# A transformer block with routed experts: the experts' PSUM bank joins the ring of the smaller work, and ScalarE's copies go last in a step

**Trace summary.** How to read it: one execution, slowest core, us unless ns; L and a number is a source line. 1 busy time by engine, 2 the same in 40 slices (tenths; PEclk the granted TensorE clock), 3 DMA queues, 4 the chain that set the end, 5 groups by cost and what they waited for, 6 DMA issues and landing times.

```text
span 973.4 us, 18680 instructions
## 1 busy us (share of the span) xinstructions
PE 730.4 (75%) x5729; PEld 532.5 (55%) x5729; DVE 686.5 (71%) x1894; ACT 625.8 (64%) x1631; POOL 574.6 (59%) x787
## 2 busy tenths in 40 slices
PE   2578687777577688886896878887886799879580
PEld 1455454444344466665665656654665677678580
DVE  3487867776977578788886777888785887465551
ACT  3499868987598678776885777766785576220110
POOL 5457546645588665454876777636965478317413
PEclk8599999898899799998998999898997999789785
DMA  3812202100131225432443443432534355779851
GB/s 92 257 54 67 66 16 52 50 28 28 52 128 44 71 78 158 123 118 63 134 150 109 116 135 115 124 96 71 162 127 125 102 172 172 249 215 289 283 186 40
DMA packets 95447, 114.78 MB, mean 118 GB/s; under 512 B 11076, under 2 KB 62839, under 8 KB 95351
## 3 DMA queue, kind: packets, MB, share of 16 engines
q1 hardware_dynamic: 88086, 103.65, 34.7%
q0 software_dynamic: 4096, 8.40, 2.7%
q10 hardware_dynamic: 3168, 1.57, 0.5%
HBM read 89.39 MB, written 24.71 MB: 117 GB/s over the span
## 4 chain that ended last, share of the span: by engine, by line
PE 40%; DVE 19%; ACT 12%; issue 10%; POOL 9%; DMA 6%; SPq 3%; ACTq 0%; POOLq 0%; DVEq 0%; PEldq 0%
PE tbank L1135 8%; PE misc L1150 8%; ACT ering L824 6%; DVE modt L876 5%; PE sbank L1216 5%; PE moebank L1202 5%; PE moebank L1189 5%; ACT tring L745 4%; POOL ering L612 3%; DVE nmax L935 3%; PE misc L1163 2%; POOL w2f L685 2%; DVE w2f L955 2%; POOL slot_in L675 2%; DMA w2f<-slot_out,sidx 2%
## 5 line engine op out<-in xcount | busy, mean ns | idle before, releaser
L612 POOL TENSOR_TENSOR ering<-ering,rden 128x512 f32<-128x512 f32 (+3 forms) x512 | 355.4, 720 | 262.8 <-DVE rden L863 261.1
L935 DVE TENSOR_REDUCE nmax<-sbank 128x1 f32<-128x512 f32 (+3 forms) x512 | 236.7, 484 | 127.4 <-PE sbank L1218 123.7
L824 ACT ACTIVATE ering<-sbank,nmax 128x512 f32<-128x512 f32 (+3 forms) x512 | 267.2, 535 | 70.8 <-DVE nmax L935 69.2
L745 ACT ACTIVATE tring<-tbank,hb,hs 128x512 f32<-128x512 f32 (+1 forms) x384 | 271.7, 710 | 55.6 <-PE tbank L1135 51.0
L1135 PE MATMUL tbank<-ident,ering 128*128 128x128 f32 x1280 | 223.3, 292 | 48.7 <-DVE modt L876 38.3
L876 DVE SCALAR_TENSOR_TENSOR modt<-tring,ha,tbank 128x512 f32<-128x512 f32 (+1 forms) x384 | 247.5, 646 | 1.8 <-DMA slot_in<-modt 1.8
L1216 PE MATMUL sbank<-kstack,qstack 128*128 128x512 bf16 (+3 forms) x512 | 149.8, 319 | 109.6 <-ACT ering L824 90.2
L1135 PEld LDWEIGHTS tbank<-ident,ering 128*128 128x128 f32 x1280 | 147.8, 150 | 91.2 <-issue 37.4
L1216 PEld LDWEIGHTS sbank<-kstack,qstack 128*128 128x128 bf16 x512 | 52.0, 102 | 188.1 <-ACT ering L824 133.0
L824 ACT ACTIVATION_READ_ACCUMULATOR ering<-sbank,nmax 128x1 f32 x512 | 109.6, 214 | 0.0
L1218 PE MATMUL sbank<-causal,identb 128*128 128x128 bf16 x512 | 103.6, 229 | 0.0
(11 more groups left out here) (173 smaller groups left out, 825.1 us busy)
## 6 DMA issues: line engine op xcount, KB each, us to landing
wt<-w_folded SPq DMA_DIRECT2D x80, 320.0 KB, 3.5
wt<-L_ffn_W_pack SPq DMA_DIRECT2D x80, 258.0 KB, 2.8
qstack<-q_scratch SPq DMA_DIRECT2D x192, 32.0 KB
ering<-w_folded SPq DMA_DIRECT2D x19, 320.0 KB, 5.0
xg<-slot_in SPq DMA_DIRECT2D x21, 256.0 KB, 3.5
slot_out<-yb SPq DMA_DIRECT2D x21, 256.0 KB, 4.0
ering<-L_ffn_W_pack SPq DMA_DIRECT2D x19, 258.0 KB, 4.1
q_scratch<-qpart SPq DMA_DIRECT2D x24, 128.0 KB
```

What stands on the lines that cost most here:

```text
L612: g.tensor_tensor(e, e, rden[:, n % ERING, i:i + 1].to_broadcast([P, w]), ALU.mult).then_inc(s_prob, 1)
L745: a.activation(tring[:, m % TRING, 0:w], tbank[:, c, 0:w], ACT.Tanh, bias=hb[:, n % H:n % H + 1], scale=hs[:, n % H:n % H + 1]).then_inc(s ...
L824: a.activation(ering[:, n % ERING, P_OFF[q]:P_OFF[q] + w], sbank[:, (CHUNKS * n + Q_BANK[i]) % 2, Q_COL[i]:Q_COL[i] + w], ACT.Exp, bias=nm ...
L935: v.tensor_reduce(nmax[:, n % ERING, i:i + 1], sbank[:, (CHUNKS * n + Q_BANK[i]) % 2, Q_COL[i]:Q_COL[i] + w], AX.X, ALU.max, negate=True). ...
```

**Timings so far.**

| | us |
|---|---|
| median of 3 runs | 977.85 |
| profiled execution | 976.04 |
| its span | 973.4 |
| TensorE matmuls busy | 730.4 (75%) |
| VectorE busy | 686.5 (71%) |
| ScalarE busy | 625.8 (64%) |
| GpSimd busy | 574.6 (59%) |
| chain that ended last | TensorE 40%, VectorE 19%, ScalarE 12%, issue 10%, GpSimd 9%, DMA 6% |

**Computes.**

```python
q, k, v = split_into_heads(x @ W_attn + b_attn)          # 8 x 16 heads x 512 x 8
att = einsum('bhqd,bhkd->bhqk', q, k) / sqrt(8)          # causal mask
probs = softmax(att)
fire = sigmoid(softplus(steepness) * (probs - 0.1 * abs(threshold)))
mod = probs * (fire + sigmoid(leak) * (1 - fire))
mod = mod / (sum(mod) + 1e-8)
x = layernorm(x + (mod @ v) @ W_proj + b_proj)
t = x @ W_in + b_in
route = top-2 of softmax(t @ W_gate + b_gate), renormalised
mid = relu(t @ W1[e] + b1[e])                            # 128 -> 512
eout = mid @ W2[e] + b2[e]                               # 512 -> 128
x = layernorm(x + (sum_e route[e] * eout[e]) @ W_out + b_out)
```

**Patch.** There is no bank for the experts alone any more: `misc` has three banks, and a table gives each use (projection, transpose, `up`, `down`, folding) a start step, a number of steps that it holds its bank, and the free bank. `place` moves a use by a step where its step already starts another use or where all three banks are held. The wait ahead of a use is for the reader of the bank's previous use, whichever that is. The relu of a tile comes one step after its `up` (before: two steps in the first two units), the `down` at least three steps after, the keep one step after that. The spacing of the second unit's tiles goes from 5.5 to 5 steps and of the third unit's scatters from 3 to 2 steps, so that the third unit's tiles can start some 14 steps earlier. Late tiles take two of the transposes' banks in turn for `down`. On ScalarE, the copies out of `misc` (`pv`, `yT`, `t1T`, `xt`, `xT`, q, k, v) now stand behind the tanh and the exponential of their step.

```diff
+SBANKS, TBANKS, RBANKS = 2, 3, 3
-SCATTER_EVERY = [3, 3, 3, 2, 1]
+SCATTER_EVERY = [3, 3, 2, 2, 1]
-TILE_EVERY = [5.5, 5.5, 3, 2, 2]
+TILE_EVERY = [5.5, 5, 3, 2, 2]
...
+USES = [(-9, 1, "vec", 0), (-8, 1, "xT", 0), (-7, 1, "q", 0), (-6, 1, "k", 0), (-5, 1, "v", 0),
+        (2, 1, "wiT", 0), (3, 2, "wgf", 0)]
+for b in range(B):
+    o = STEPS * b
+    if b:
+        USES += [(o + XT_AT, 2, "xT", b), (o + Q_AT, 2, "q", b), (o + K_AT, 2, "k", b), (o + V_AT, 2, "v", b)]
+    USES += [(o + at, 5, f"pv{g}", b) for g, at in enumerate(PV_AT)] + [(o + at, 2, f"yt{g}", b) for g, at in enumerate(YT_AT)]
...
+def place(step, name, which, back=False):
+
+    while step in TAKEN or max(BUSY[step], BUSY[step + 1]) >= RBANKS:
+        step += -1 if back else 1
+    TAKEN.add(step)
+    BUSY.update((step, step + 1))
+    USES.append((step, 2, name, which))
+    return step
+
+
+for e in range(E):
+    FOLD_AT.append(place(6 if not e else max(6 + 6 * e, FOLD2_AT[-1] + 1), "turn", e))
+    FOLD2_AT.append(place(FOLD_AT[-1] + 2, "fold", e))
...
-        ats.append(t0 if not j else ats[0] + int(TILE_EVERY[u] * j) if ats[-1] < LATE_AT else ats[-1] + 2)
+        at = t0 if not j else int(ats[0] + TILE_EVERY[u] * j) if ats[-1] < LATE_AT else ats[-1] + 2
+        if j and at < LATE_AT:
+            at = max(at, ats[-1] + 3, downs[-1] - 1)
+        if j % XG == 0:
+            XTS.append((place(at - 3, "xt", (u, j // XG), back=(at >= LATE_AT)), u, j // XG))
+            at = max(at, XTS[-1][0] + 2)
+        if at < LATE_AT:
+            at = place(at, "up", (u, j))
+            downs.append(place(at + 3, "down", (u, j)))
+        else:
+            downs.append(at + 4)
+        ats.append(at)
     TILE_AT.append(ats)
-def lags(at, u):
-
-    return (1, 4, 5) if at >= LATE_AT else (2, 4, 5) if TILE_EVERY[u] > 5 else (1, 2, 3)
+    DOWN_AT.append(downs)
+    RELU_AT.append([at + 1 for at in ats])
+    KEEP_AT.append([at + 1 for at in downs])
...
-        moebank = ps("moebank", [P, 512])
-        misc = ps("misc", [P, 2, 512])
+        misc = ps("misc", [P, RBANKS, 512])
...
+            n = TILE0[u] + j
+            return (tbank[:, n % 2, :] if n >= LATE_TILE else misc[:, misc_bank("down", (u, j)), :])[:, 0:C]
...
             def misc_free(name, which):
 
-                n = misc_use(name, which)
-                if n > 2:
-                    pe.wait_ge(misc_emptied[n % 2], misc_turn(name, which) - 1)
+                if PREVIOUS[name, which]:
+                    last, k = PREVIOUS[name, which]
+                    if last == "up":
+                        pe.wait_ge(s_mid, TILE0[k[0]] + k[1] + 1)
+                    elif last == "down":
+                        pe.wait_ge(s_keep, TILE0[k[0]] + k[1] + 1)
...
+                    else:
+                        pe.wait_ge(misc_emptied[misc_bank(last, k)], misc_turn(last, k))
                 return misc[:, misc_bank(name, which), :]
...
                 if n < LATE_TILE:
-                    if n:
-                        pe.wait_ge(s_keep, n)
+                    misc_free("up", (u, j))
...
+                for c in range(CHUNKS):
+                    n, r = divmod(step - TANH_LAG - T_AT[c], NT)
+                    if r == 0 and 0 <= n < HEADS:
+                        tanh(n, c)
...
                 for gr in range(NG):
                     for b in at_batch(step, PV_AT[gr] + 4):
                         misc_copy(f"pv{gr}", b, yraw[:, :])
...
-                for c in range(CHUNKS):
-                    n, r = divmod(step - TANH_LAG - T_AT[c], NT)
-                    if r == 0 and 0 <= n < HEADS:
-                        tanh(n, c)
```

More of the change, by code:

```diff
@@ L77 @@
 IDS_AT = [r + 8 for r in ROUTE_AT]
-SCATTER_EVERY = [3, 3, 3, 2, 1]
+SCATTER_EVERY = [3, 3, 2, 2, 1]
 SCATTER_AT = [[r + 9 + d * i for i in range(2 * n)] for r, d, n in zip(ROUTE_AT, SCATTER_EVERY, NU)]
-TILE_EVERY = [5.5, 5.5, 3, 2, 2]
 LATE_AT = STEPS * B + 12
-TILE_AT = []
+TILE_EVERY = [5.5, 5, 3, 2, 2]
+FOLD_AT, FOLD2_AT = [], []
+C2_AT = STEPS + 5
+USES = [(-9, 1, "vec", 0), (-8, 1, "xT", 0), (-7, 1, "q", 0), (-6, 1, "k", 0), (-5, 1, "v", 0),
[5 more added lines that the diff above has]
+    USES += [(o + at, 5, f"pv{g}", b) for g, at in enumerate(PV_AT)] + [(o + at, 2, f"yt{g}", b) for g, at in enumerate(YT_AT)]
+    USES += [(o + YOT_AT, 2, "yT", b), (o + PROJ_AT, 2, "proj", b), (o + T1T_AT, 2, "t1T", b), (o + H_AT, 2, "h", b),
+             (o + GATE_AT, 2, "gate", b)]
+USES += [(at, 2, "cnt", u) for u, at in enumerate(CNT_AT)]
+USES += [(C2_AT, 2, "turn", E), (C2_AT + 2, 9, "fold", E)]
+TAKEN = {use[0] for use in USES}
+assert len(TAKEN) == len(USES)
+BUSY = collections.Counter(at + i for at, steps, _, _ in USES for i in range(steps))
+assert max(BUSY.values()) <= RBANKS
+def place(step, name, which, back=False):
[8 more added lines that the diff above has]
+    FOLD2_AT.append(place(FOLD_AT[-1] + 2, "fold", e))
+TILE_AT, RELU_AT, DOWN_AT, KEEP_AT = [], [], [], []
+XTS = []
 for u in range(len(UNITS)):
@@ L88 @@
         t0 = max(t0, LATE_AT)
-    ats = []
+    ats, downs = [], []
     for j in range(TILES[u]):
-        ats.append(t0 if not j else ats[0] + int(TILE_EVERY[u] * j) if ats[-1] < LATE_AT else ats[-1] + 2)
+        at = t0 if not j else int(ats[0] + TILE_EVERY[u] * j) if ats[-1] < LATE_AT else ats[-1] + 2
[10 more added lines that the diff above has]
+        ats.append(at)
     TILE_AT.append(ats)
-def lags(at, u):
-    return (1, 4, 5) if at >= LATE_AT else (2, 4, 5) if TILE_EVERY[u] > 5 else (1, 2, 3)
-RELU_AT, DOWN_AT, KEEP_AT = [[[at + lags(at, u)[k] for at in TILE_AT[u]] for u in range(len(UNITS))] for k in range(3)]
+    DOWN_AT.append(downs)
+    RELU_AT.append([at + 1 for at in ats])
+    KEEP_AT.append([at + 1 for at in downs])
 LATE_TILE = sum(at < LATE_AT for ats in TILE_AT for at in ats)
+for ats in (TILE_AT, DOWN_AT):
+    flat_ats = [at for u in ats for at in u]
+    assert flat_ats == sorted(flat_ats)
+XTS.sort()
+assert [(u, g) for _, u, g in XTS] == sorted((u, g) for _, u, g in XTS)
 XLOAD_AT = [s[-1] + 1 for s in SCATTER_AT]
@@ L114 @@
 T1B_AT = [STEPS * b + 97 for b in range(B)]
-FOLD_AT = [6 + 7 * e for e in range(E)]
-C2_AT = STEPS + 6
 END = max(LN2B_AT) + 4
[L121 to L143, removed]
+USES.sort(key=lambda use: use[0])
+BANK, PREVIOUS = {}, {}
+held = [(-99, None)] * RBANKS
+for at, steps, name, which in USES:
+    free = [n for n in range(RBANKS) if held[n][0] <= at]
+    assert free, (at, name, which)
+    n = max(free, key=lambda n: (-held[n][0], n))
+    BANK[name, which], PREVIOUS[name, which] = n, held[n][1]
+    held[n] = (at + steps, (name, which))
+COUNTED = [[(name, which) for _, _, name, which in USES if BANK[name, which] == n and name not in ("up", "down", "turn", "fold", "wiT", "wgf")]
+           for n in range(RBANKS)]
+TURN = {use: i + 1 for uses in COUNTED for i, use in enumerate(uses)}
 XT_OF = [(u, g) for u in range(len(UNITS)) for g in range(GROUPS[u])]
@@ L160 @@
              for j in range(TILES[u])] for u in range(len(UNITS))]
-def misc_use(name, which):
-    return USE_NO[name, which]
 def misc_bank(name, which):
-    return USE_NO[name, which] % 2
+    return BANK[name, which]
 def misc_turn(name, which):
-    return (USE_NO[name, which] + 1) // 2
+    return TURN[name, which]
 def mod_place(n):
@@ L333, in weights, with up_bank, down_bank @@
             return ering[:, :, :].rearrange("p r n -> p (r n)")[:, start + first:start + last]
[L335 to L341, removed]
+        def up_bank(u, j):
+            n = TILE0[u] + j
+            return sbank[:, n % 2, :] if n >= LATE_TILE else misc[:, misc_bank("up", (u, j)), :]
+        def down_bank(u, j):
+            n = TILE0[u] + j
+            return (tbank[:, n % 2, :] if n >= LATE_TILE else misc[:, misc_bank("down", (u, j)), :])[:, 0:C]
         qk_dram = [nc.dram_tensor(f"{n}_scratch", (B, 3, HD, H, T), BF16).ap() for n in "qk"]
@@ L369, in build @@
         s_c2st = sem("s_c2st")
-        misc_filled = [sem(f"misc_filled{n}") for n in range(2)]
-        misc_emptied = [sem(f"misc_emptied{n}") for n in range(2)]
+        misc_filled = [sem(f"misc_filled{n}") for n in range(RBANKS)]
+        misc_emptied = [sem(f"misc_emptied{n}") for n in range(RBANKS)]
         s_q32 = sem("s_q32")
@@ L526, in _ @@
                 for e in range(E):
-                    if step == FOLD_AT[e] + 5:
+                    if step == FOLD2_AT[e] + 3:
                         sp.wait_ge(s_folded, e + 1)
@@ L767, in _ @@
                             a.dma_start(out_t[b], osb[:, :, :]).then_inc(s_out, 16)
+                if step == 2:
+                    act.wait_ge(s_wiT, 1)
+                    a.activation(wiT[:, :], misc[:, misc_bank("wiT", 0), 0:C], ACT.Copy).then_inc(s_wiT, 1)
+                for e in range(E):
+                    if step == FOLD_AT[e] + 1:
+                        act.wait_ge(s_fturn, e + 1)
+                        if e >= 2:
+                            act.wait_ge(s_fmul, e - 1)
```

(74 more changed lines are left out.)

21 lines of the change are left out of this document (12 added, 9 removed).

**Outcome.** The kernel now needs 2.4% less time.

The changed kernel takes 955.43 us (median of 4 runs, 954.04 to 956.48), the kernel before in the same comparison 978.21 us. The ratio is 0.976, with an interval of 0.974 to 0.978: 2.4% faster, 22.8 us. The forecast was 963 us.

What follows compares the result with a forecast made beforehand. In the attention the engines run in lockstep, each step limited by the order in which engines meet their waits. Gains of 13 + 3 + 2 = 18 us take 978 to 960 us, taken as 963, between 945 and 979.

Steps and rivals of the forecast that it cites:

- the experts' banks: In the attention, tiles no longer wait on the keep of the tile before, 8.9 us; some returns, so 3 us gained.
- the moved tiles: Third unit starts some 14 steps earlier, so one or two tiles leave the tail for the attention: 2 us net.
- the order on ScalarE: In the attention, tanh and exponential ahead of 64 us of ScalarE waits; a fifth comes back: 13 us.
- The ring: Shared banks in the attention end tiles' waits on the previous keep, 8.9 us, partly returning as other waits: 3 us gained.
- The tail: After the attention, one or two tiles fewer at 1.8 us of TensorE each plus equal time of steps: 2 us net.
- The three terms: Gains forecast for the attention and tail: 13 us from ScalarE's order, 3 us from tiles' keep waits, 2 us from moved tiles.
- The 3 us that the forecast took off its own sum: Whole kernel: waits of one engine tend to reappear on another, so 963 us was taken in place of 960 us.
- The way to the other side: TensorE waits for late ScalarE copies and an earlier relu: 0.5 us for some 70 copies, costing 22 us, 1000 us; slower 0.16.

**Why the prediction was right, and where it was not.**

The forecast was 963 us, faster by 15; the kernel takes 955.4 us, faster by 22.8. Direction, range and main mechanism held. The terms of the sum did not: the experts' banks were worth some 8 us more than forecast and the moved tiles some 7 us less, and that these two errors nearly cancel is luck.

**The main cause is the order on ScalarE, and that was forecast.** Its waits ahead of the copies (85.8 us over the attention) held tanh and exponentials that were ready, and TensorE then waited for a bank of scores: 86.0 us over the attention, 70.4 with the order alone changed. In the whole change this wait is 85.3 us, hardly shorter than before, because the new banks and tables lengthen it: with them and the old order it was 110.6. With this order alone, the kernel before falls to 0.9841 of its time; with the copies put back, the changed kernel rises from 0.9763 to 0.9925 of it; added to the changed paces in the old banks, the order takes 1.0050 to 0.9887. Three times 1.6%, each uncertain by some 0.4%: about 16 us of the 22.8. Where TensorE's clock stayed full, most heads repeat to a few hundredths of a us; of heads 8 to 56, those with the full clock on both sides give up 7.4 us (27 heads), 8.1 us (32) and 8.2 us (32) to this edit in the three pairs. In the sum the order stood with 13 us, a fifth of 64 us of waits: the right mechanism, a little undersized, with a fifth that no row gave. The Trainium skill's page "PSUM — Partial Sum Buffer", in its section on engine and sequencer instructions, calls the queues of ScalarE and VectorE strict FIFO; the traces agree, as the exponential of head 27 ran at 181.25 us behind a copy that had waited 0.56 us, and ahead of the copy (175.71 and 176.37 us) when it stood ahead of it in the list.

**The ring was undersized, and priced by the wrong wait: 3 us forecast, 10 to 12 us measured.** The step priced only TensorE's wait on a keep (the subtraction that empties the experts' bank), 8.9 us less some of it. With nearly the same paces and the same order, three shared banks in place of one and two take the ratio from 0.9887 to 0.9763, and in the old order from 1.0050 to 0.9925: 1.2% both times. With the third unit's slots ready equally early on both sides it is 1.0 to 1.1% (0.9865 to 0.9763, and 0.9887 to 0.9781), uncertain by 0.6 and 0.7%. TensorE's waits on a keep, 11.4 us over the attention, are gone, but they are gone (0.4 us) with the changed paces in the old banks too, in a kernel that is slower than before; so they are not what the ring gave. Half of them were one wait of 5.7 us in head 93, where the changed kernel has 6.4 us for an exponential instead: that some would return under another name was forecast. What the traces do show is VectorE waiting less for `up` and `down`: 60.0 us over the attention with the changed paces in the old banks, 40.5 with the ring, both in the old order; 61.0 and 42.0 in the new. Why is not shown. The change brings two things at once, the sharing of the banks and a table in which no two uses start in one step, while in the old banks with the changed paces 38 steps ahead of step 524 start two; no run takes them apart.

Nor do the traces place this gain. Heads 112 to 127 took 108.6 us before and 92.4 after, and 99.1 with the changed paces and order and slots as early, but the old banks. Yet five tiles fewer stand in them after (12 `up`, before 17), and part is clock, as their windows show (window, length, busy us of TensorE, its weight loads, VectorE, ScalarE and GpSimd; the third number from the end is the granted clock); before:

```profile
710.41:819.04 108.63, 90.32 (x750) 69.61 (x748) 82.26 (x229) 70.89 (x189) 69.91 (x92) 0.95 0.44 135
```

and after:

```profile
697.05:789.47 92.42, 75.10 (x651) 55.27 (x657) 77.89 (x220) 68.72 (x184) 64.44 (x86) 1.00 0.45 135
```

At an equal clock of 0.95, the changed kernel with its third unit's slots moved 4 steps nearer to their first use takes 98.1 us for these heads, with a wait of 2.9 us for the slots in them, against the 99.1 of the old banks. The slots are a small part of the whole: moving them so takes it only from 0.9763 to 0.9781, which is within the interval. The Trainium skill's page "Perfetto Trace Analysis", under "Optimization Strategy", says that the same gap repeating on the engine that should be saturated can mean that there is not enough SBUF or PSUM for the next tile, and names buffer count and tile sizes. Here the gap on the keep went by the tiles' pace alone, from 11.4 to 0.4 us, with the banks as they were, and the ring has as many banks as one and two.

**The tail went the other way.** The forecast had one or two tiles leave it, for 2 us, since the third unit starts some 14 steps earlier. Its first tile stands only 10 steps earlier (step 462, before 472), and the single start per step and the distance from `up` to `down` stretch that unit from 3 steps a tile to 4 and more, so 60 tiles lie ahead of step 524 and not 64. The tail took 165.2 us, before 154.4. The changed paces alone, in the old banks and the old order, made the kernel 0.5% slower than before, 5 us. The step that failed is that an earlier start was taken for more tiles done, without counting the starts that the table has room for.

**The three terms.** Order 1.6%, ring 1.2%, paces -0.5% make the 2.4% measured; that they add up is no proof, since they are steps of one chain of kernels from before to after. The evidence is that each of the first two comes out the same in every pair of kernels that differ by it: 16, 12 and -5 us, where the forecast had 13, 3 and 2. The 3 us that the forecast took off its own sum, because waits tend to reappear on another engine, had no row behind them; without this it would have been 960 us.

**The way to the other side did not come.** It had the change cost 22 us, with a late copy at 0.5 us of TensorE for each of some 70; the trace of before has 88 such copies in the attention. TensorE waited for the late `yraw` 17 times, 4.0 us in all, 0.24 us each: the scores of that step stand ahead of the transpose and cover most of the copy.

**What stays open.** What the ring's 1.0 to 1.2% come from, as said above. In heads 8 to 56, where hardly a tile runs, the profiles seem to give the ring 6 to 8 us with the new order (275.6 to 270.0 and 267.8) and 1 us with the old (280.3 to 279.5). Most of that is clock: in the heads that ran at the full clock in both profiles it is 1.4 us (160.3 to 158.9, 31 heads) and 0.9 us (185.0 to 184.1, 35 heads). What is left shows in heads 8 to 20, beside the foldings of the experts' weights, whose places the new table moves, and in head 55.

**What to carry to other kernels.**

On an engine that works through one list, put what is ready and feeds the longest chain ahead of what waits for another engine in the same step, and price the copy that goes late by what the next engine still has to do before it needs it. A wait on a bank is not the price of the bank: here the wait went by the tiles' pace alone, and the kernel got slower, while banks and table together were worth 1% in which that wait had no part. When a table decides places, count what it yields in each stretch before pricing where work goes. And before two profiles are compared by stretch, set aside the parts in which the clock differed.

**What the runs showed of the hardware.**

TensorE's granted clock falls to half in stretches of a few microseconds (25 of them and 180 us in all in the profile of before, 22 and 179 us in that of after), and which piece of work they hit moves from run to run. In head 46 TensorE's list is the same in the kernel before and in that with the order alone; the window of that head before:

```profile
288.90:294.14 5.24, 4.62 (x44) 2.27 (x45) 3.70 (x10) 4.26 (x12) 4.88 (x8) 1.00 0.06 25
```

and with the order alone:

```profile
282.76:290.60 7.84, 7.06 (x43) 3.25 (x45) 3.71 (x10) 4.37 (x12) 6.35 (x9) 0.60 0.13 44
```

The granted clock is 1.00 and 0.60, that is all at the upper of the two levels, 2.4 GHz, and mostly at the lower, 1.2 GHz. The Trainium skill's page "TensorE: Matmul & The Clock Gate", in "What's actually happening", shows these two levels and calls the gate's setting binary; the trace agrees, as no stretch of the clock's record stands between them. The changed kernel and the one with its third unit's scatters moved have the same instructions until step 420, in head 105, and still differ by 2.2 us in heads 8 to 56 (267.8 and 270.0), with 41.0 and 47.8 us at the lower level: a difference of that size between stretches of two single profiles says nothing. In the 32 of these heads that ran at the full clock in both, they take 164.70 and 164.74 us, so heads picked in this way repeat closely enough to compare kernels by them.
